# Contextual position attention on one core: who spreads the floors of levels 5 to 3, and a new order of ScalarE's work in each unit

**Profiler page.** The page is one execution under the profiler, slowest core; times in us unless marked ns, Lnnn a source line. Parts: engine busy times, 40 slices in busy tenths (PEclk is TensorE's granted clock), DMA queues, the critical chain, the costliest instruction groups (busy, mean ns, idle before and its releaser), DMA issues. The chain is left out here.

```text
span 3873.2 us, 46748 instructions
## 1 busy us (share of the span) xinstructions
PE 3114.6 (80%) x17600; PEld 2353.1 (61%) x17600; DVE 2437.5 (63%) x4187; ACT 1820.3 (47%) x2489; POOL 222.6 (6%) x137
## 2 busy tenths in 40 slices
PE   4888788788785697987799979999879775888788
PEld 3666666665664465665566656666656554666666
DVE  3433433433433899998999979999999993222322
ACT  1122122122121686876677767878767662111111
POOL 0000000000001000100001000100100000000000
PEclk8687687687686787888888888888988787999899
DMA  2011011011013221211212211212211114112111
GB/s 102 6 43 49 5 43 49 5 43 49 5 43 80 37 40 20 40 39 22 38 22 40 39 23 39 40 23 40 39 22 39 22 38 102 39 39 73 44 39 42
DMA packets 301210, 151.18 MB, mean 39 GB/s; under 512 B 204612, under 2 KB 292424, under 8 KB 300616
## 3 DMA queue, kind: packets, MB, share of 16 engines
q1 hardware_dynamic: 300872, 147.26, 16.3%
HBM read 101.10 MB, written 46.14 MB: 38 GB/s over the span
## 5 line engine op out<-in xcount | busy, mean ns | idle before, releaser
L1201 PE MATMUL banks_at<-at_k,at_q 128*128 128x512 bf16 (+2 forms) x3126 | 637.1, 341 | 51.3 <-DVE at_minus_top L1643 49.3
L1294 PEld LDWEIGHTS banks_at<-at_v,at_probs_t 128*128 128x128 f32 x4096 | 545.1, 211 | 180.6 <-ACT at_probs_t L1423 90.6
L1294 PE MATMUL banks_at<-at_v,at_probs_t 128*128 128x64 f32 x4096 | 556.9, 295 | 52.6 <-DVE at_out L1652 37.4
L1201 PEld LDWEIGHTS banks_at<-at_k,at_q 128*128 128x128 bf16 x3126 | 257.6, 105 | 260.6 <-issue 109.2
L1534 DVE COPY_PREDICATED at_routed<-at_lifted,at_routed 128x1024 f32<-128x1024 int16 x260 | 344.3, 1324 | 98.9 <-ACT at_routed L1411 91.7
L1411 ACT COPY at_routed<-at_routed 128x1024 f32<-128x1024 f32 x325 | 338.9, 1043 | 134.0 <-DVE at_routed L1534 134.0
L1271 PE MATMUL banks_at<-at_slants,keep_ident 128*128 128x256 f32 x514 | 280.1, 634 | 93.2 <-DVE at_slants L1544 93.2
L1423 ACT COPY at_probs_t<-banks_at 128x1024 f32<-128x1024 f32 x256 | 256.5, 1002 | 128.7 <-PE banks_at L1282 128.1
L1282 PE MATMUL banks_at<-keep_ident,at_logits 128*128 128x128 f32 x2048 | 306.4, 299 | 12.4 <-ACT at_logits L1416 8.4
L1643 DVE CUSTOM_DVE_ANT_0 at_logits<-banks_at,at_cope 128x1024 f32<-128x1024 f32 x256 | 311.3, 1216 | 1.2 <-PE banks_at L1201 0.3
L1282 PEld LDWEIGHTS banks_at<-keep_ident,at_logits 128*128 128x128 f32 x2048 | 267.9, 158 | 54.0 <-issue 31.3
(11 more groups left out here) (278 smaller groups left out, 4802.9 us busy)
## 6 DMA issues: line engine op xcount, KB each, us to landing
at_k<-scratch_k SPq DMA_DIRECT2D x36, 384.0 KB, 5.2
scratch_q<-l_q SPq DMA_DIRECT2D x16, 768.0 KB, 5.8
scratch_k<-l_k SPq DMA_DIRECT2D x16, 768.0 KB, 5.3
l_w<-in_L_ffn_w SPq DMA_DIRECT2D x16, 704.0 KB, 4.8
at_q<-scratch_q SPq DMA_DIRECT2D x72, 128.0 KB, 3.2
at_q<-scratch_q SPq DMA_DIRECT2D x36, 256.0 KB, 4.0
at_k<-scratch_k SPq DMA_DIRECT2D x36, 256.0 KB, 5.8
at_v<-scratch_v SPq DMA_DIRECT2D x36, 256.0 KB, 6.0
```

Source lines behind the costliest of these rows:

```text
L1201: last = nc.tensor.matmul(out, q[:, slot, tile, query_part, :], keys(key_part), start=(step == 0), stop=(step == len(PRODUCTS) - 1))
L1294: last = nc.tensor.matmul(bank[:, 6, t * DH:(t + 1) * DH], probs_t[:, done % 2, m * P:(m + 1) * P], v[:, slot, m, :], start=(m == 0), stop ...
```

**Starting point.**

| what | value |
|---|---|
| median of three runs | 3882.48 us |
| the profiled execution | 3874.91 us, span 3873.2 us |
| TensorE matmul busy | 3114.6 us (80%) |
| VectorE busy | 2437.5 us (63%) |
| ScalarE busy | 1820.3 us (47%) |
| 1800 to 2800 us, inside the attention stage | TensorE 860.50 us, VectorE 904.94 us, ScalarE 765.29 us |

**Computes.**

```python
def _cope(q, sim, pos_emb):
    G = jax.nn.sigmoid(sim)
    P = jnp.flip(jnp.cumsum(jnp.flip(G, axis=-1), axis=-1), axis=-1)
    P = jnp.minimum(P, T_MAX - 1)                 # T_MAX = 64
    P_floor_i, P_ceil_i = floor(P), ceil(P)
    E = jnp.einsum('bnc,ct->bnt', q, pos_emb)
    w = P - floor(P)
    return w * take_along_axis(E, P_ceil_i) + (1.0 - w) * take_along_axis(E, P_floor_i)

sim = jnp.einsum('bid,bjd->bij', q, k) * scale
sim = sim + _cope(q, sim, pos_emb)
attn = jax.nn.softmax(sim, axis=-1)
out = jnp.einsum('bij,bjd->bid', attn, v)
```

**Patch.** VectorE's lift of levels 5, 4 and 3 reads the floors themselves through an access pattern that repeats each window's first floor, and adds the ramp in the same instruction. ScalarE's three copies of repeated floors are gone. ScalarE's lifts of levels 2 and 1 come directly after the lay of level 5, and its exponentials, lays and copies of turned probabilities stand in another order. VectorE's `odd` and `frac` are computed in level 1.

```diff
-            def spread_floors(g, level):
-                if level == LEVELS - 1:
+            def lift_by_scalar(g, level):
+                if level == LIFTED_BY_SCALAR:
                     act.wait_ge(sig["floors16"], g + 1)
                 h = 1 << level
                 starts, windows = window_starts(level)
-                if level > LIFTED_BY_SCALAR:
-                    nc.scalar.copy(windows, starts).then_inc(sig["spread"], 1)
-                    return
-
                 for r in range(h):
                     last = nc.scalar.activation(windows[:, :, r, :], starts[:, :, r, :], ACT.Copy, bias=float(h - 1 - r))
-                last.then_inc(sig["spread"], 1)
+                last.then_inc(sig["lifted"], 1)
...
                     lay(m, n, 5)
-                    spread_floors(n, 5)
+                    lift_by_scalar(n, 2)
+                    lift_by_scalar(n, 1)
                     exponential(n, 0)
-                    spread_floors(n, 4)
                     lay(m, n, 4)
-                    spread_floors(n, 3)
                     turned(n, 0)
+                    exponential(n, 1)
                     lay(m, n, 3)
-                    spread_floors(n, 2)
-                    exponential(n, 1)
+                    turned(n, 1)
                     lay(m, n, 2)
-                    spread_floors(n, 1)
-                    turned(n, 1)
+                    exponential(n, 2)
                     lay(m, n, 1)
-                    exponential(n, 2)
+                    turned(n, 2)
                     lay(m, n, 0)
-                    turned(n, 2)
                     exponential(n, 3)
...
-                link.tick(nc.vector.tensor_scalar(odd[:], floors16[:], 1, None, ALU.bitwise_and))
 
                 def lift(level):
-                    dve.wait_ge(sig["spread"], g * (LEVELS - 1) + LEVELS - level)
                     if level <= LIFTED_BY_SCALAR:
+                        dve.wait_ge(sig["lifted"], g * LIFTED_BY_SCALAR + LIFTED_BY_SCALAR + 1 - level)
                         return
-                    link.tick(nc.vector.tensor_tensor(lifted[:, level - 1], lifted[:, level - 1], lifts[:, level - 1],
-                                                      ALU.add))
+                    starts, windows = window_starts(level)
+                    link.tick(nc.vector.tensor_tensor(
+                        windows, starts, lifts[:, level - 1].rearrange("p (i r) t -> p i r t", r=1 << level), ALU.add))
...
-                    elif level == 0:
+                    elif level == 1:
                         link.tick(nc.vector.tensor_scalar(
                             flat(frac[:]).bitcast(I32), flat(posn[:]).bitcast(I32), FRACTION_BITS, OFFSET_BITS,
                             ALU.bitwise_and, ALU.bitwise_or))
+                        link.tick(nc.vector.tensor_scalar(odd[:], floors16[:], 1, None, ALU.bitwise_and))
+                    elif level == 0:
                         between(3)
                         link.sync()
```

More of the change, by code:

```diff
@@ L1041, in build_attention @@
             nc, ctx, "at",
-            "dve gate_sim tanhs gate tanhs_ahead gate_ahead scanned low counted flag floors16 spread laid picked slants encoded filled "
+            "dve gate_sim tanhs gate tanhs_ahead gate_ahead scanned low counted flag floors16 lifted laid picked slants encoded filled "
             "table table_out sim logits exp turned turned_out av out "
@@ L1433, in _ @@
             lay(0, 0, 5)
-            for level in reversed(range(1, LEVELS)):
-                spread_floors(0, level)
+            for level in reversed(range(1, LIFTED_BY_SCALAR + 1)):
+                lift_by_scalar(0, level)
             for level in reversed(range(LEVELS - 1)):
```

**Forecast.** VectorE, busy 905 of 1000 us, was taken to set the attention stage's pace. 3.3 + 0.8 - 0.4 = 3.7 us a unit, times 64 units, 237 us, taken as 220 us for the clock: 4103 us, range 4035 to 4165.

**Outcome.** The kernel now needs 4.8% more time.

The changed kernel took 4066.84 us, the median of four runs (4063.55 to 4070.90), against 3880.41 us for the kernel before, four runs beside it: a ratio of 1.0484 with a 95% interval of 1.0466 to 1.0503, slower by 186 us.

A forecast was written before the change was run, and what follows sets the result against it.

The forecast's parts named there:

- Direction and place: Attention stage: the lay of level 0 is held behind the third turned copy; slower, chance 0.92.
- The lifts keep their speed: VectorE's lifts in the attention stage: reading repeated floors doesn't slow them, they stay at 0.68 us.
- The selection of level 0 starts 3.3 us later: End of the lookup: its lay follows the third turned copy, so it starts near 2489.1 instead of 2485.80.
- A further 0.8 us for `logits` of the third tile, less 0.4 for `odd`: Lay 3 behind the second exponential and lay 2 behind the second turned copy add 0.8 us; moving `odd` returns 0.4.
- Nothing gives back what level 0 loses: The third turn hangs on the third tile's `logits`, issued two levels earlier, so the 3.3 us a unit stays lost.
- the first term: Level 0 in the attention stage: its selection starts later behind the third turned copy, 3.3 us a unit.
- A better clock gives some back: TensorE: a somewhat better granted clock while it idles may return a little, so 220 us is taken instead of 237.
- The hole ahead of level 1 becomes part of a longer wait at level 0: VectorE: moving `odd` and `frac` fills the 1.26 us hole at level 1, which only joins the wait at level 0.
- The strongest way to the other side: TensorE turns the third tile early enough; VectorE's holes close by about 1.3 us a unit: 3800 us; faster, chance 0.06.

**Why the prediction came out as it did.**

In what follows a unit is one round of the attention stage (64 of them, four tiles of 128 queries each), a turn is TensorE's transpose of one tile's probabilities, a turned copy is ScalarE's copy of it out of PSUM, and a lay is ScalarE's copy of one half of the candidates, which VectorE's selection of that level then overwrites under a mask. Times within a unit run from its first `logits`, over the 56 units without extra blocks.

**The cause of the loss.** The new order of ScalarE's instructions puts the copy of the third tile's turned probabilities ahead of the lay of level 0, and the second tile's ahead of the lay of level 2. A copy waits for TensorE, and the lay behind it, which VectorE needs next, waits with it. With both lays ahead of their copies again and nothing else undone, the kernel took 3824.05 us instead of 4066.84 us. The lay of level 0 is the one that sets the time: freeing it alone gave 3951.90 us, freeing the lay of level 2 alone gave 4071.85 us, no gain. The Trainium skill, page "PSUM — Partial Sum Buffer", section "Engine vs sequencer instructions", says that ScalarE's queue is strictly first in, first out; the trace agrees: a copy of the changed kernel stood 2.37 us for its turn, and the lay of level 0 behind it, whose own input was ready 1.65 us earlier, started only at the copy's end.

**Direction and place: right.** The prediction said that the lay of level 0 would be held behind the third turn, which TensorE reaches only after the table and the gate scores of unit n+2, and that the unit would grow. It forecast 4103 us (4035 to 4165); 4066.84 us was measured.

**The lifts keep their speed: right.** The prediction said that a lift that reads repeated floors takes as long as a packed one: 681 ns on average before and after. With the direct lifts alone the kernel took 3871.65 us, ratio 0.9987 (0.9973 to 1.0002).

**The selection of level 0 starts 3.3 us later: nearly right.** It starts 3.14 us later, 21.46 against 18.32 us (medians); on average 3.10 us, 21.47 against 18.37. Held alone in the kernel before, by a swap of the third turned copy and the lay of level 0, it made the kernel 261 us slower, 4137.26 against 3876.69 us.

**A further 0.8 us for `logits` of the third tile, less 0.4 for `odd`: this step failed.** The prediction held that the third turn hangs on the third tile's `logits`, so that a later `logits` would shift everything behind it. The third `logits` did come 0.28 us later (11.10 against 10.82 us), and all of that came ahead of the second `logits` (5.34 against 5.06 us), where VectorE waited for scores, 33.5 us in all against 0.3. The lay of level 3, which was to bring part of the 0.8 us, held its selection by 0.06 us on average, and the lay of level 2, which was to bring the rest, serves a selection that stands behind these `logits`. And the third turn didn't move with it: it started 18.32 us into the unit, and 18.35 us before. Here are the turns of the second and third tile (line 1282) and between them the end of the third tile's exponential, in one unit of the kernel before and one of the changed kernel:

```profile
2478.96 1.09 PE L1282 MATMUL banks_at<-keep_ident,at_logits 128*128 128x128 f32 x8
...
2483.69 0.19 ACT L1416 ACTIVATION_READ_ACCUMULATOR at_logits<-at_logits,at_minus_top 128x1 f32 x1
...
2485.83 1.04 PE L1282 MATMUL banks_at<-keep_ident,at_logits 128*128 128x128 f32 x8
```

```profile
2716.10 1.04 PE L1282 MATMUL banks_at<-keep_ident,at_logits 128*128 128x128 f32 x8
...
2720.08 0.19 ACT L1412 ACTIVATION_READ_ACCUMULATOR at_logits<-at_logits,at_minus_top 128x1 f32 x1
...
2722.93 1.04 PE L1282 MATMUL banks_at<-keep_ident,at_logits 128*128 128x128 f32 x8
```

The exponential that this turn needs had ended 1.9 us ahead of it before and 2.7 us ahead of it after, and in none of the 56 units of either trace was TensorE idle just ahead of the third turn. What sets it is TensorE's own work since the second turn, scores, products, table and gate scores: 6.87 us before and 6.84 us after. The second turn started at 11.49 us before and 11.47 us after. Before, it started as the second tile's exponential ended (11.43 us); after, that exponential had ended at 8.44 us, since it now stands ahead of the lay of level 3, and the turn followed TensorE's products without a gap. Where the kernel before got the swap of the third turned copy alone, the exponential kept its late place, and the second turn waited for it to 11.89 us. No run moved the exponential by itself.

That kernel also shows why one swap can cost 70 us more than the whole change, 4137.26 against 4066.84 us. Its third turn starts on average at 19.38 us, against 18.34 in the changed kernel; 1.04 us times 64 units are 67 us. Of the 1.04 us, 0.45 is the second turn and 0.59 is the work between the two turns, which took 8.5 us in 22 of the 56 units, at a granted clock of 0.80. Why the changed kernel has no such unit stays open.

**Nothing gives back what level 0 loses: missed, by a little.** From the selection of level 0 to the next unit's first `logits` it took 9.88 us on average before and 9.64 after. VectorE's wait for the gates, 12 times and 14.0 us in all before, is gone. Those 12 waits lay in the 12 of 56 units in which TensorE's work between the second and third turn took 8.4 to 8.5 us, at a granted clock of 0.80, and ScalarE's gates, which it writes behind the third turned copy, came late with it. On average 3.10 - 0.24 is 2.86 us a unit, and 64 units make 183 us; 186 us were measured. The sum of the prediction was 3.7 us a unit and 237 us. Of the 0.84 us between the two, 0.4 is the later third turn, which didn't come, 0.24 is what was given back here, and 0.2 is the first term, 3.3 us for 3.10.

**A better clock gives some back: right in size by luck.** The prediction took 17 us off, on the ground that TensorE idles more; no run shows that idling raises the clock. The granted clock went down, from 0.825 to 0.813 over the span, and from 0.85 to 0.83 between 1800 and 2800 us. Only between the second and the third turn was it better, 1.00 in all 56 units where it had been 0.80 in 12 of them, and there it gave back the 14.0 us of waits for gates.

**The hole ahead of level 1 becomes part of a longer wait at level 0: right in part.** VectorE's idle time ahead of the selection of level 1 went from 1.28 us a unit to 0.04, but what took its place stands at two selections: 1.88 us at level 2 (0.14 before) and 1.76 us at level 0 (none before). The wait at level 2 costs nothing on top: freeing the lay of level 2 in the changed kernel moved VectorE's idle time from level 2 to level 0 and left the total at 4071.85 us against 4066.84.

**The strongest way to the other side** was that TensorE would reach the third turn early enough to hold no lay. It didn't: ScalarE idled 417.2 us ahead of its turned copies, against 128.7 us before. But the gain that it named, holes of VectorE closed, exists: with both lays put back ahead of their copies the rest of the change brings 53 us, 3824.05 against 3876.69 us. Direct lifts alone bring none of it that can be measured, so it comes with the rest: the early lifts of levels 2 and 1, the exponentials ahead of the lays, `odd` and `frac` in level 1, or these together with the direct lifts. The runs don't divide it further.

**What to carry to other kernels.**

In an engine that works in program order, an instruction's own cost is the smaller question; ask whom the next instruction in its queue is for, and put what the busiest engine needs next ahead of anything that waits for a third engine. Look at the idle time ahead of an instruction that moves forward: the 1.66 us a unit that ScalarE idled for a turn cost nothing while a lay had already gone, and cost the unit its pace once a lay stood behind it. Waits in a chain hide one another: undoing one may show nothing and still be worth 128 us after the other, so undo them singly and together before acquitting one.

**What the runs showed of the hardware that was not expected.**

The granted clock of TensorE moves with the order of ScalarE's work, and by more than the share of busy time suggests. Windows of the changed kernel in one unit (window, busy us of TensorE matmuls, its weight loads, VectorE, ScalarE and GpSimd, granted clock, DMA share, GB/s):

```profile
2691.00:2701.00 10.00, 5.72 (x47) 4.67 (x44) 8.28 (x11) 7.02 (x10) 2.66 (x1) 0.92 0.43 62
2701.00:2706.50 5.50, 5.05 (x22) 4.36 (x23) 5.39 (x11) 2.89 (x7) 0.00 (x0) 0.50 0.02 4
```

TensorE had waited 4.26 us, from 2697.2 to 2701.4, for the slants (VectorE's last step of the lookup); the grant fell within that wait, and behind it TensorE ran at 0.50, the lower of its two levels (1.2 GHz). The products with v took 3.51 us in that stretch instead of 1.89 us, and the first scores of the next unit 2.31 us; the second `logits` waited 0.61 us for them. The Trainium skill, page "TensorE: Matmul & The Clock Gate", section "What's actually happening", says that idleness of the array brings it to the half rate; the trace agrees, 0.50 after that wait. A wait of this length is not needed for it: in the kernel before TensorE waited 1.43 us at this place, and the grant was 0.50 from 2494.5 to 2498.8 us; with both lays free it waited 1.40 us and the grant stayed at 1.00 from 2702.5 to 2709.0 us. What decides between the two isn't shown. With both lays free the same scores took 1.25 us, and between 1800 and 2800 us the three kernels stand like this, first before, then changed, then with both lays free:

```profile
1800.00:2800.00 1000.00, 860.50 (x5619) 626.61 (x5620) 904.94 (x1452) 765.29 (x1085) 90.48 (x34) 0.85 0.17 33
```

```profile
1800.00:2800.00 1000.00, 775.81 (x5034) 578.57 (x5033) 830.92 (x1348) 605.11 (x886) 81.87 (x31) 0.83 0.15 29
```

```profile
1800.00:2800.00 1000.00, 825.93 (x5864) 597.55 (x5865) 947.28 (x1506) 702.84 (x1028) 93.12 (x35) 0.95 0.17 34
```

The last kernel issues the most matmuls in that millisecond (5864) and is granted 0.95, while its busy time lies between the other two, since each matmul takes less. How much of its 53 us comes through the clock and how much through VectorE's waits stays open.
